# Another prelude for a fused attention and mixture-of-experts kernel: transfer order, early table loads, reordered first fills

## Chip, cores, metric

One Trainium2 chip; the kernel is one program on eight cores, each with its own inputs. The metric is the time of the slowest core in device microseconds; the median over runs counts.

## What is computed

One block of a transformer over 2048 tokens of width 128: layer norm with a modulation, attention with 16 heads, layer norm again, and a mixture of 8 experts with the best two chosen.

```python
mod = (silu(c) @ wmod).reshape(1, 6, 1, -1)          # c: 1x128, wmod: 128x768
sa, ca, ga, sb, cb, gb = (mod[:, i] for i in range(6))
ga, gb = (sign(g) * maximum(abs(g), 0.25) for g in (ga, gb))
h = layernorm(x) * (1 + ca) + sa                     # x: 1x2048x128
x = x + ga * attention(h, W_qkv, W_out)              # 16 heads of 64, softmax over 2048 keys
h = layernorm(x) * (1 + cb) + sb
x = x + gb * experts(h, Wg, W1, W2, W3)              # 8 experts, hidden 256, top 2
```

## The kernel before

Each core owns 256 query tokens, and all 2048 tokens serve it as keys and values. x lies in 16 tiles of 128 tokens, rolled so that the core's own tokens are tiles 0 and 1; tiles go by chunks of four (512 tokens), so there are four chunks. Heads go in 8 groups of two; a group's queries are 512 columns. Products of float32 accuracy are made of a rounded high part and a low part (zt_high and zt_low for the normalised keys, q_high and q_low, zv_high and zv_low, p_high and p_low).

The prelude (about the first 28 us) is what the diff touches; after it run 64 steps of scores, exponentials and values, and then the experts. All engines are programmed by hand, each with its own order of instructions and waits on semaphores:

- SP issues the input transfers in one queue (lines 380 to 399): c, the first third of wmod, x's first quarter, half of wk, two quarters of x, half of wq, x's last quarter, and then the rest of wmod, wk, wq, wv, wout and wg.
- VectorE (from line 790) clears bk_pairs, takes statistics and means of x's first quarter, and then goes through the chunks: `chunk_roots` (half variance, three newton steps after ScalarE's root) interleaved with the statistics of the next chunk (line 735), the shift (L809), and the normalised tiles that are its own (z_own for the queries, some of z_aug for the keys, L780). Then it reduces nine products of keys and queries to maxima (L823, `maximum`), writes the negative maxima (L838), and the low part of the second group's queries.
- ScalarE: silu of c, the modulation (mods), cmat_k (line 545) and cmat_v (547, 548), inverse roots by Ln (L552) and Exp (L554) in `chunk_root`, and copies out of PSUM: bk_pairs (`key_weights`, L529), qk (`query_key_weights`, L534), a_own (L568), q_high (L537), zt_high (`turned_tokens`, L575) and the staging copies of the turned chunks (`stage`, L578), the second modulation (L586 to L588), and zv_high (L597).
- GpSimd: constants, the other tiles of z_aug (L439) as each chunk's shift arrives, then four zt_low (L445), each behind one staging copy, five steps on the gates (L450 to L458), zv_low (L461), and the low part of the probabilities of steps 1 to 5 (L360); the other steps' low parts are VectorE's (L360).
- TensorE fills PSUM banks in the order of `START_FILLS`: mods, bk_first (L1077), m_first (L1083), own (L1110), bk0 (L1077), q0 (L1089), z0 (L1122), m0 (L1083), z1, mods2 (L1249, L1251), z2, z3, q1, m1. The number after a name is its bank; `fill` waits until the bank's last user was taken by ScalarE (semaphore act_took, counted in the same order) and VectorE (dve_took). z2, z3 and q1 are put between the first maxima (`BETWEEN`).

A step of the main loop makes scores (L1292 to L1294), up to four products for maxima of later groups (L1158), and the values of two steps before (L1324, L1325, L1334). The product for a maximum waits until VectorE took the maximum two before it.

The lines before the first root on ScalarE and the chunk's beginning on VectorE:

```python
            act.wait_ge(consts, CONST_EPS)
            chunk_root(0)
            act.wait_ge(zeroed, 1)
            key_weights(slice(0, 1), filled_by("bk_first")[:, 0:P], act_took)
```

Of the kernel before, what the change touches and what calls it, by code (L numbers as in the profile page):

```python
# [27 lines left out]
P = 128  # L28
# [54 lines left out]

START_FILLS = {"mods": 0, "bk_first": 4, "m_first": 5, "own": 2, "bk0": 1, "q0": 7, "z0": 0, "m0": 3, "z1": 1, "mods2": 6,
               "z2": 2, "z3": 3, "q1": 6, "m1": 7}

# [8 lines left out]
def build_program():  # L95
    nc = bass.Bass("TRN2", target_bir_lowering=False)

    def dram_in(name, shape):
        return nc.dram_tensor(name, shape, F32, kind="ExternalInput").ap()

    X = dram_in("x_dram", [P, KT, P])
    C = dram_in("c_dram", [P, 1])
# [11 lines left out]
    def sb(name, shape, dt=F32, where=ctx):  # L114
        return where.enter_context(nc.sbuf_tensor(name, shape, dt))
# [4 lines left out]
    with ctx:  # L120
# [30 lines left out]
        out_t = sb("out_t", [P, OWN])  # L151
        eps = sb("eps", [P, 1])
        rank = sb("rank", [P, QT, E])
# [225 lines left out]
        def _(sp):  # L379
            sp.dma_start(silu_c[:, 0:1], C).then_inc(c_in, 16)  # L380
            sp.dma_start(wmod[:, 0:2 * P], WMOD[:, 0:2 * P]).then_inc(wmod_in[0], 16)
            half_heads, half_groups = HEADS * DH // 2, GROUPS // 2
            wk_half = [slice(half_heads * n, half_heads * (n + 1)) for n in range(2)]
            wq_half = [slice(half_groups * n, half_groups * (n + 1)) for n in range(2)]
            sp.dma_start(x[:, 0:4, :], X[:, 0:4, :]).then_inc(x_in[0], 16)
            sp.dma_start(wk[:, wk_half[0]], WK[:, wk_half[0]]).then_inc(wk_in[0], 16)
            for n in (1, 2):
                sp.dma_start(x[:, 4 * n:4 * n + 4, :], X[:, 4 * n:4 * n + 4, :]).then_inc(x_in[n], 16)
            sp.dma_start(wq_t[:, wq_half[0], :], WQ_T[:, wq_half[0], :]).then_inc(wq_in[0], 16)
            sp.dma_start(x[:, 12:16, :], X[:, 12:16, :]).then_inc(x_in[3], 16)  # L390
            sp.dma_start(wmod[:, 2 * P:6 * P], WMOD[:, 2 * P:6 * P]).then_inc(wmod_in[1], 16)
            sp.dma_start(wk[:, wk_half[1]], WK[:, wk_half[1]]).then_inc(wk_in[1], 16)
            sp.dma_start(wq_t[:, wq_half[1], :], WQ_T[:, wq_half[1], :]).then_inc(wq_in[1], 16)
            sp.dma_start(wv[:, :], WV).then_inc(wv_in, 16)
# [118 lines left out]
        def _(act):  # L513

            act.wait_ge(c_in, 16)
            act.activation(silu_c[:, 1:2], silu_c[:, 0:1], ACT.Silu).then_inc(silu_c_ok, 1)
            act.wait_ge(silu_c_ok, 1)
            act.wait_ge(consts, 1)
            act.activation(c_wide[:, :], ones[:, :], ACT.Copy, scale=silu_c[:, 1:2]).then_inc(c_wide_ok, 1)

            def filled_by(name):
                act.wait_ge(filled, start_fills.index(name) + 1)
                return start_bank(name)
# [8 lines left out]
            def query_key_weights(pairs, bank, took):  # L532

                act.copy(qk[:, pairs, :].rearrange("p g n -> p (g n)"), bank).then_inc(took, 1)  # L534
# [10 lines left out]
            act.activation(cmat_k[:, :], spread[:, :], ACT.Copy, scale=mods[:, 1:2]).then_inc(act_took, 1)  # L545
            act.wait_ge(act_took, 1)
            act.copy(cmat_v[:, 1:P], cmat_k[:, 1:P])
            act.copy(cmat_v[:, 0:1], mods[:, 0:1]).then_inc(cmat_ok, 1)

# [9 lines left out]


            act.wait_ge(consts, CONST_EPS)
            chunk_root(0)
            act.wait_ge(zeroed, 1)
            key_weights(slice(0, 1), filled_by("bk_first")[:, 0:P], act_took)
            chunk_root(1)
            query_key_weights(slice(0, 1), filled_by("m_first")[:, 0:2 * P], act_took)
            bank = filled_by("own")
            act.activation(a_own[:, :], bank[:, 0:OWN], ACT.Identity, bias=mods[:, 0:1], scale=mods[:, 1:2]).then_inc(act_took, 1)  # L568
            chunk_root(2)
            key_weights(slice(1, 4), filled_by("bk0")[:, 0:3 * P], act_took)  # L570
            start_queries(0)
            chunk_root(3)

            def turned_tokens(n):
# [4 lines left out]

            turned_tokens(0)  # L580
            query_key_weights(slice(1, 2), filled_by("m0")[:, 0:2 * P], act_took)
            turned_tokens(1)
            stage(0)
# [11 lines left out]
            act.wait_ge(consts, 6)  # L595
            start_queries(1)
            act.copy(zv_high[:, :, :], z_aug[:, :, :]).then_inc(zv_high_ok, 1)  # L597
            query_key_weights(slice(2, 4), filled_by("m1"), act_took)
# [456 lines left out]
        def _(pe):  # L1055
# [55 lines left out]
            ins.then_inc(filled, 1)  # L1111
            scaled_weights(fill("bk0"), range(1, 4), wk, cmat_k).then_inc(filled, 1)

            def turn_tokens(n):
# [10 lines left out]
            pe.wait_ge(act_took, act_takes.index("own") + 1)  # L1125
            start_queries(0)
            pe.wait_ge(consts, 6)
            turn_tokens(0)
            bank = fill("m0")
            pe.wait_ge(act_took, act_takes.index("bk0") + 1)  # L1130
            query_key_weights(bank, range(1, 2)).then_inc(filled, 1)
            turn_tokens(1)

# [348 lines left out]
```

## Time and profile before

| | |
|---|---|
| median of 3 runs | 291.69 us (290.8 to 291.85) |
| profiled execution | 291.75 us; spans of its cores 287.7 to 290.2 us |
| busy, slowest core | PE 268.3 us (92%), VectorE 212.2 (73%), ScalarE 177.6 (61%), GpSimd 75.7 (26%) |
| chain that ended last | PE 83%, VectorE 5%, issue 4%, ScalarE 3%, DMA 2% |

The profiled core is core 3, the slowest. PE is TensorE's matmuls, PEld its weight loads, ACT ScalarE, DVE VectorE, POOL GpSimd, SPq the queue of SP. A timeline row gives when an instruction starts and how long it takes, and in brackets how long its engine stood idle before it and what ended that.

### The profile page before, as it was taken

To read this page: it belongs to the slowest core of one execution; us is meant where nothing else is said; L and a number is where in the kernel's file an instruction comes from. 1 tells how busy PE (TensorE), PEld (TensorE's weight loads), DVE (VectorE), ACT (ScalarE), POOL (GpSimd) and SP (SyncE) were. 2 spreads that over 40 slices of the span, in tenths; PEclk is the share of its full clock that TensorE was granted. 3 is DMA by queue.
4 is the path that set the end of the run, shared out by engine and by line. 5 is a ranking of instruction groups with operands and counts; after the bars stand their busy time and mean duration, and the time that the engine had idled before them with its cause. 6 is when DMAs were issued, how large, how long until landed. Compare 5 with 4: busy or idle time off the path is not lost.

```text
span 290.2 us, 5059 instructions; the slowest of 8 cores (287.7 to 290.2 us)
## 1 busy us (share of the span) xinstructions
PE 268.3 (92%) x1427; PEld 227.3 (78%) x1427; DVE 212.2 (73%) x384; ACT 177.6 (61%) x226; POOL 75.7 (26%) x85
## 2 busy tenths in 40 slices
PE   1297969999999999999999999999999999998986
PEld 1184758998878888888888888888888889996766
DVE  2589775668687758777888788888888863576871
ACT  3477725555756666656666656676566768664661
POOL 5059954481000000000000000034565791000210
PEclk9999979999999999999999999999999999999999
DMA  4950000000000000000009400000000000000000
GB/s 63 335 93 1 2 0 0 2 1 2 0 2 0 1 2 1 0 2 0 0 0 271 167 0 3 0 0 2 1 0 2 1 0 2 0 3 0 0 3 19
DMA packets 3586, 7.16 MB, mean 25 GB/s; under 512 B 588, under 2 KB 1896, under 8 KB 3176
## 3 DMA queue, kind: packets, MB, share of 16 engines
q1 hardware_dynamic: 3560, 6.84, 8.6%
q8 instruction: 13, 0.21, 0.3%
q14 instruction: 13, 0.11, 0.1%
HBM read 6.69 MB, written 0.13 MB: 24 GB/s over the span
## 4 chain that ended last, share of the span: by engine, by line
PE 83%; DVE 5%; issue 4%; ACT 3%; DMA 2%; SPq 0%; POOL 0%; DVEq 0%; ACTq 0%; POOLq 0%
PE psum L1158 11%; PE psum L1293 10%; PE psum L1292 10%; PE psum L1294 10%; PE psum L1324 10%; PE psum L1325 10%; PE psum L1334 10%; DMA x<-x_dram 2%; PE psum L1232 2%; PE psum L1089 2%; DVE max_parts L823 1%; PE psum L1220 1%; PE psum L1077 1%; PE psum L1083 1%; PE psum L1409 1%
## 5 line engine op out<-in xcount | busy, mean ns | idle before, releaser
L823 DVE TENSOR_REDUCE max_parts<-psum 128x1 f32<-128x512 f32 x128 | 87.2, 690 | 35.8 <-PE psum L1158 32.8
L649 ACT ACTIVATE probs<-psum 128x1024 f32<-128x1024 f32 x63 | 64.7, 1026 | 66.9 <-PE psum L1294 66.9
L360 DVE TENSOR_TENSOR p_low<-probs,p_high 128x1024 fp32r<-128x1024 f32 x58 | 77.9, 1344 | 8.2 <-ACT p_high L654 7.5
L654 ACT CAST p_high<-probs 128x1024 fp32r<-128x1024 f32 x63 | 66.2, 1051 | 8.8
L1292 PE MATMUL psum<-q_high,zt_high 128*128 128x512 f32 (+1 forms) x160 | 60.0, 375 | 0.0
L1293 PE MATMUL psum<-q_low,zt_high 128*128 128x512 f32 (+1 forms) x160 | 56.0, 350 | 0.0
L1294 PE MATMUL psum<-q_high,zt_low 128*128 128x512 f32 (+1 forms) x160 | 55.9, 349 | 0.0
L1158 PE MATMUL psum<-zt_high,q_high 128*128 128x512 f32 x128 | 51.4, 405 | 3.3 <-DVE max_parts L823 3.0
L1324 PE MATMUL psum<-p_high,zv_high 128*128 128x512 f32 (+1 forms) x160 | 53.8, 349 | 0.0
L1325 PE MATMUL psum<-p_high,zv_low 128*128 128x512 f32 (+1 forms) x160 | 53.7, 348 | 0.0
L1334 PE MATMUL psum<-p_low,zv_high 128*128 128x512 f32 (+1 forms) x160 | 40.4, 350 | 0.0
L487 POOL TENSOR_TENSOR w<-w,gate_rows 128x512 f32<-128x512 f32 x4 | 5.2, 1302 | 129.6 <-DVE p_low L360 129.6
L1325 PEld LDWEIGHTS psum<-p_high,zv_low 128*128 128x128 f32 x160 | 30.6, 191 | 4.2
L1324 PEld LDWEIGHTS psum<-p_high,zv_high 128*128 128x128 f32 x160 | 30.7, 192 | 3.8
L1294 PEld LDWEIGHTS psum<-q_high,zt_low 128*128 128x128 f32 x160 | 30.5, 190 | 4.0
L1293 PEld LDWEIGHTS psum<-q_low,zt_high 128*128 128x128 f32 x160 | 30.6, 191 | 3.7
L1292 PEld LDWEIGHTS psum<-q_high,zt_high 128*128 128x128 f32 x160 | 30.6, 191 | 3.6
L1158 PEld LDWEIGHTS psum<-zt_high,q_high 128*128 128x128 f32 x128 | 24.3, 190 | 9.8 <-issue 5.8
L1334 PEld LDWEIGHTS psum<-p_low,zv_high 128*128 128x128 f32 x160 | 26.9, 189 | 4.4
L499 POOL TENSOR_TENSOR w_low<-w,w_high 128x512 fp32r<-128x512 f32 x12 | 17.1, 1422 | 12.4 <-DVE p_low L360 11.5
L360 POOL TENSOR_TENSOR p_low<-probs,p_high 128x1024 fp32r<-128x1024 f32 x5 | 12.9, 2571 | 11.7 <-ACT p_high L654 11.7
L509 POOL TENSOR_SCALAR up<-up,comb 128x256 f32<-128x256 f32 x6 | 2.8, 482 | 34.9 <-DVE comb L970 34.9
(146 smaller groups left out, 284.1 us busy)
## 6 DMA issues: line engine op xcount, KB each, us to landing
w<-w_dram SPq DMA_DIRECT2D x3, 1024.0 KB, 10.6
x<-x_dram SPq DMA_DIRECT2D x4, 256.0 KB, 7.4
wk<-wk_dram SPq DMA_DIRECT2D x2, 256.0 KB, 8.1
wq_t<-wq_t_dram SPq DMA_DIRECT2D x2, 256.0 KB, 8.7
wv<-wv_dram SPq DMA_DIRECT2D x1, 512.0 KB, 10.6
wout_pairs<-wout_dram SPq DMA_DIRECT2D x2, 256.0 KB, 10.4
wmod<-wmod_dram SPq DMA_DIRECT2D x1, 256.0 KB, 8.3
wmod<-wmod_dram SPq DMA_DIRECT2D x1, 128.0 KB, 3.6
```

The source lines that it names most:

```text
L360: engine.tensor_tensor(p_low[:, s % SLOTS, :], probs[:, s % 2, :], p_high[:, s % SLOTS, :].bitcast(F32), ALU.subtract).then_inc(low_ok[by], 1)
L499: pool.tensor_tensor(low[:, cols], w[:, cols], high[:, cols].bitcast(F32), ALU.subtract).then_inc(w_split, 1)
L649: act.activation(probs[:, s % 2, :], psum[:, SCORE + 2 * (s % 2):SCORE + 2 * (s % 2) + 2, :] .rearrange("p a n -> p (a n)"), ACT.Exp, scal ...
L654: act.copy(p_high[:, s % SLOTS, :], probs[:, s % 2, :]).then_inc(high_ok, 1)
L823: dve.tensor_reduce(max_parts[:, g % 2, n:n + 1], aux_bank(work), AX_X, ALU.max).then_inc(aux_taken, 1)
L1158: pe.matmul(aux_bank(work), q_high[:, col:col + P], zt_high[:, BANK * c:BANK * (c + 1)], start=True, stop=True).then_inc(aux_filled, 1)
L1292: pe.matmul(bank, zt_high[:, keys], step_queries(q_high, s), start=True, stop=False)
L1293: pe.matmul(bank, zt_high[:, keys], step_queries(q_low, s), start=False, stop=False)
L1294: ins = pe.matmul(bank, zt_low[:, keys], step_queries(q_high, s), start=False, stop=True)
L1324: pe.matmul(sums(s), zv_high[:, tile, :], high, start=(first_of_sums(s) and i == 0), stop=False)
L1325: pe.matmul(sums(s), zv_low[:, tile, :], high, start=False, stop=False)
L1334: ins = pe.matmul(sums(s), zv_high[:, tile, :], low, start=False, stop=(last_of_sums(s) and i == len(parts(s)) - 1))
```

## The change

- x's array in DRAM is laid out by quarters, each in one contiguous piece (partition, four tiles, 128), where before a quarter was 2 KB out of each partition's 8 KB.
- wk and wq are no longer loaded in halves but as the first group (64 KB each, 512 bytes per partition) and the other seven (448 KB each). The order is now c, wmod's first part, x 0, wk first, x 1, wq first, x 2, x 3, wk rest, wq rest, wmod's rest, wv.
- ScalarE does a silu on a column of ones ahead of the wait for c, and an Ln on one ahead of the wait for the modulation, both into a new tile warm.
- ScalarE copies bk_first before the first root, and m_first before the second; bk0 is copied after the fourth root, m0 after z1; cmat_v is made after q1.
- TensorE fills q0 before bk0, and m0 after z1; bk0 and m0 wait for the second parts of wk and wq. Some banks change: z1 has 3, m0 1, z3 1.

```diff
-START_FILLS = {"mods": 0, "bk_first": 4, "m_first": 5, "own": 2, "bk0": 1, "q0": 7, "z0": 0, "m0": 3, "z1": 1, "mods2": 6,
-               "z2": 2, "z3": 3, "q1": 6, "m1": 7}
+START_FILLS = {"mods": 0, "bk_first": 4, "m_first": 5, "own": 2, "q0": 7, "bk0": 1, "z0": 0, "z1": 3, "m0": 1, "mods2": 6,
+               "z2": 2, "z3": 1, "q1": 6, "m1": 7}
...
-    X = dram_in("x_dram", [P, KT, P])
+    X = dram_in("x_dram", [KEY_CHUNKS, P, KT // KEY_CHUNKS, P])
...
-            sp.dma_start(x[:, 0:4, :], X[:, 0:4, :]).then_inc(x_in[0], 16)
-            sp.dma_start(wk[:, wk_half[0]], WK[:, wk_half[0]]).then_inc(wk_in[0], 16)
-            for n in (1, 2):
-                sp.dma_start(x[:, 4 * n:4 * n + 4, :], X[:, 4 * n:4 * n + 4, :]).then_inc(x_in[n], 16)
-            sp.dma_start(wq_t[:, wq_half[0], :], WQ_T[:, wq_half[0], :]).then_inc(wq_in[0], 16)
-            sp.dma_start(x[:, 12:16, :], X[:, 12:16, :]).then_inc(x_in[3], 16)
+            wk_part = [slice(0, P), slice(P, HEADS * DH)]
+            wq_part = [slice(0, 1), slice(1, GROUPS)]
+            sp.dma_start(x[:, 0:4, :], X[0]).then_inc(x_in[0], 16)
+            sp.dma_start(wk[:, wk_part[0]], WK[:, wk_part[0]]).then_inc(wk_in[0], 16)
+            sp.dma_start(x[:, 4:8, :], X[1]).then_inc(x_in[1], 16)
+            sp.dma_start(wq_t[:, wq_part[0], :], WQ_T[:, wq_part[0], :]).then_inc(wq_in[0], 16)
+            for n in (2, 3):
+                sp.dma_start(x[:, 4 * n:4 * n + 4, :], X[n]).then_inc(x_in[n], 16)
+            sp.dma_start(wk[:, wk_part[1]], WK[:, wk_part[1]]).then_inc(wk_in[1], 16)
+            sp.dma_start(wq_t[:, wq_part[1], :], WQ_T[:, wq_part[1], :]).then_inc(wq_in[1], 16)
             sp.dma_start(wmod[:, 2 * P:6 * P], WMOD[:, 2 * P:6 * P]).then_inc(wmod_in[1], 16)
-            sp.dma_start(wk[:, wk_half[1]], WK[:, wk_half[1]]).then_inc(wk_in[1], 16)
-            sp.dma_start(wq_t[:, wq_half[1], :], WQ_T[:, wq_half[1], :]).then_inc(wq_in[1], 16)
...
+            act.wait_ge(consts, 1)
+            act.activation(warm[:, 0:1], ones[:, 0:1], ACT.Silu)
             act.wait_ge(c_in, 16)
             act.activation(silu_c[:, 1:2], silu_c[:, 0:1], ACT.Silu).then_inc(silu_c_ok, 1)
             act.wait_ge(silu_c_ok, 1)
-            act.wait_ge(consts, 1)
             act.activation(c_wide[:, :], ones[:, :], ACT.Copy, scale=silu_c[:, 1:2]).then_inc(c_wide_ok, 1)
+            act.activation(warm[:, 1:2], ones[:, 0:1], ACT.Ln)
...
-            act.wait_ge(act_took, 1)
-            act.copy(cmat_v[:, 1:P], cmat_k[:, 1:P])
-            act.copy(cmat_v[:, 0:1], mods[:, 0:1]).then_inc(cmat_ok, 1)
...
+            act.wait_ge(zeroed, 1)
+            key_weights(slice(0, 1), filled_by("bk_first")[:, 0:P], act_took)
             act.wait_ge(consts, CONST_EPS)
             chunk_root(0)
-            act.wait_ge(zeroed, 1)
-            key_weights(slice(0, 1), filled_by("bk_first")[:, 0:P], act_took)
+            query_key_weights(slice(0, 1), filled_by("m_first")[:, 0:2 * P], act_took)
             chunk_root(1)
-            query_key_weights(slice(0, 1), filled_by("m_first")[:, 0:2 * P], act_took)
             bank = filled_by("own")
             act.activation(a_own[:, :], bank[:, 0:OWN], ACT.Identity, bias=mods[:, 0:1], scale=mods[:, 1:2]).then_inc(act_took, 1)
             chunk_root(2)
-            key_weights(slice(1, 4), filled_by("bk0")[:, 0:3 * P], act_took)
             start_queries(0)
             chunk_root(3)
+            key_weights(slice(1, 4), filled_by("bk0")[:, 0:3 * P], act_took)
...
             turned_tokens(0)
+            turned_tokens(1)
             query_key_weights(slice(1, 2), filled_by("m0")[:, 0:2 * P], act_took)
-            turned_tokens(1)
             stage(0)
...
             start_queries(1)
+            act.wait_ge(act_took, act_takes.index("mods") + 1)
+            act.copy(cmat_v[:, 1:P], cmat_k[:, 1:P])
+            act.copy(cmat_v[:, 0:1], mods[:, 0:1]).then_inc(cmat_ok, 1)
             act.copy(zv_high[:, :, :], z_aug[:, :, :]).then_inc(zv_high_ok, 1)
...
-            scaled_weights(fill("bk0"), range(1, 4), wk, cmat_k).then_inc(filled, 1)
...
             start_queries(0)
+            bank = fill("bk0")
+            pe.wait_ge(wk_in[1], 16)
+            scaled_weights(bank, range(1, 4), wk, cmat_k).then_inc(filled, 1)
             pe.wait_ge(consts, 6)
             turn_tokens(0)
+            turn_tokens(1)
             bank = fill("m0")
             pe.wait_ge(act_took, act_takes.index("bk0") + 1)
+            pe.wait_ge(wq_in[1], 16)
             query_key_weights(bank, range(1, 2)).then_inc(filled, 1)
-            turn_tokens(1)
```

## Rows read from the trace of the kernel before

**Rows 1.** Cores: span and mean granted TensorE clock of each core.

```profile
core 1: 288.7 us, clock 1.000
...
core 3: 290.2 us, clock 0.994
```

**Rows 2.** Timeline, core 3: start us, duration us, engine, line, operation, count [idle before].

```profile
32.12 4.57 POOL L461 TENSOR_TENSOR zv_low<-z_aug,zv_high 128x2048 fp32r<-128x2048 f32 x1
...
33.83 3.94 DVE L360 TENSOR_TENSOR p_low<-probs,p_high 128x1024 fp32r<-128x1024 f32 x1
...
35.93 0.28 PE L1294 MATMUL psum<-q_high,zt_low 128*128 128x256 f32 x1
...
38.62 0.77 PE L1158 MATMUL psum<-zt_high,q_high 128*128 128x512 f32 x1 [2.41 <-DVE max_parts L823]
```

**Rows 3.** The page's costliest groups: count, then busy us, mean ns, idle before.

```profile
L360 DVE TENSOR_TENSOR p_low<-probs,p_high 128x1024 fp32r<-128x1024 f32 x58 | 77.9, 1344 | 8.2 <-ACT p_high L654 7.5
```

**Rows 4.** Timeline, core 3, GpSimd at the end of the normalisation.

```profile
21.38 0.95 POOL L439 TENSOR_SCALAR z_aug<-x,rstd,shift 128x127 f32<-128x127 f32 x2 [0.53 <-DVE shift L809]
...
22.30 4.98 POOL L445 TENSOR_TENSOR zt_low<-probs,zt_high 128x512 fp32r<-128x512 f32 x4
```

**Rows 5.** Windows, core 3: stretch, busy us (count) by engine, clock, DMA share, GB/s.

```profile
38.00:40.00 2.00, 1.38 (x5) 1.32 (x6) 1.90 (x5) 0.00 (x0) 1.98 (x1) 0.62 0.00 0
```

**Rows 6.** Timeline, core 3, from c's arrival to the first newton step.

```profile
3.14 1.28 ACT L516 ACT_TABLE_LOAD   x1 [3.14 <-DMA silu_c<-c_dram]
...
8.93 0.87 DVE L735 BATCH_NORM_STATS2 stats<-x 128x6 f32<-128x128 f32 x4 [5.61 <-DMA x<-x_dram]
...
9.66 0.77 PE L1077 MATMUL psum<-cmat_k,wk 128*128 128x128 f32 x2 [3.33 <-DMA wk<-wk_dram]
...
10.37 1.28 ACT L552 ACT_TABLE_LOAD   x1 [2.69 <-DVE mv L742]
...
11.66 0.30 ACT L552 ACTIVATE log_var<-mv,eps 128x4 f32<-128x4 f32 x1
...
12.19 0.53 ACT L529 COPY bk_pairs<-psum 64x128 f32<-64x128 f32 x2
12.36 0.16 DVE L756 TENSOR_TENSOR newton<-rstd 128x4 f32<-128x4 f32 x1 [1.59 <-ACT rstd L554]
```

**Rows 7.** Windows, core 3, columns as in rows 5: 2 KB and 512-byte transfers.

```profile
8.00:10.00 2.00, 0.34 (x1) 0.37 (x2) 0.96 (x5) 0.00 (x0) 0.00 (x0) 1.00 1.00 384
...
14.00:16.00 2.00, 1.60 (x9) 1.57 (x9) 2.00 (x11) 1.28 (x4) 1.62 (x3) 1.00 1.12 164
```

**Rows 8.** Timeline of core 2: the first statistics of x's second quarter.

```profile
11.52 0.29 DVE L735 BATCH_NORM_STATS2 stats<-x 128x6 f32<-128x128 f32 x1
```

**Rows 9.** DMA issues: queue, count, KB each, us from issue to landing; timeline, SP.

```profile
wv<-wv_dram SPq DMA_DIRECT2D x1, 512.0 KB, 10.6
...
8.23 0.44 SPq L394 DMA_DIRECT2D wv<-wv_dram  x1
```

**Rows 10.** Timeline, core 3: copies of ScalarE, weight loads of TensorE, first maxima.

```profile
17.53 0.94 ACT L529 COPY bk_pairs<-psum 64x384 f32<-64x384 f32 x2
...
18.59 0.30 PEld L1083 LDWEIGHTS psum<-bk_pairs,wq_t 128*128 128x128 f32 x2 [0.27 <-issue]
...
19.45 0.53 PEld L1249 LDWEIGHTS psum<-silu_c,wmod 128*128 128x128 f32 x4
...
19.83 0.57 ACT L575 CAST zt_high<-psum 128x512 fp32r<-128x512 f32 x1
...
20.51 0.31 PEld L1158 LDWEIGHTS psum<-zt_high,q_high 128*128 128x128 f32 x2
...
21.04 0.61 ACT L578 COPY probs<-psum 128x512 f32<-128x512 f32 x1
...
21.63 5.09 DVE L823 TENSOR_REDUCE max_parts<-psum 128x1 f32<-128x512 f32 x8
```

**Rows 11.** Timeline, core 3: TensorE's pause behind the first maxima.

```profile
27.14 0.38 PE L1168 MATMUL psum<-ident,max_q 128*1 128x128 f32 x2 [1.09 <-DVE max_q L828]
```

More of the change, by code:

```diff
@@ L151, in build_program @@
         out_t = sb("out_t", [P, OWN])
-        eps = sb("eps", [P, 1])
+        eps, warm = sb("eps", [P, 1]), sb("warm", [P, 2])
         rank = sb("rank", [P, QT, E])
@@ L381, in _ @@
             sp.dma_start(wmod[:, 0:2 * P], WMOD[:, 0:2 * P]).then_inc(wmod_in[0], 16)
-            half_heads, half_groups = HEADS * DH // 2, GROUPS // 2
-            wk_half = [slice(half_heads * n, half_heads * (n + 1)) for n in range(2)]
-            wq_half = [slice(half_groups * n, half_groups * (n + 1)) for n in range(2)]
-            sp.dma_start(x[:, 0:4, :], X[:, 0:4, :]).then_inc(x_in[0], 16)
-            sp.dma_start(wk[:, wk_half[0]], WK[:, wk_half[0]]).then_inc(wk_in[0], 16)
-            for n in (1, 2):
-                sp.dma_start(x[:, 4 * n:4 * n + 4, :], X[:, 4 * n:4 * n + 4, :]).then_inc(x_in[n], 16)
-            sp.dma_start(wq_t[:, wq_half[0], :], WQ_T[:, wq_half[0], :]).then_inc(wq_in[0], 16)
-            sp.dma_start(x[:, 12:16, :], X[:, 12:16, :]).then_inc(x_in[3], 16)
+            wk_part = [slice(0, P), slice(P, HEADS * DH)]
[8 more added lines that the diff above has]
+            sp.dma_start(wq_t[:, wq_part[1], :], WQ_T[:, wq_part[1], :]).then_inc(wq_in[1], 16)
             sp.dma_start(wmod[:, 2 * P:6 * P], WMOD[:, 2 * P:6 * P]).then_inc(wmod_in[1], 16)
-            sp.dma_start(wk[:, wk_half[1]], WK[:, wk_half[1]]).then_inc(wk_in[1], 16)
-            sp.dma_start(wq_t[:, wq_half[1], :], WQ_T[:, wq_half[1], :]).then_inc(wq_in[1], 16)
             sp.dma_start(wv[:, :], WV).then_inc(wv_in, 16)
@@ L1476 @@
         rolled = np.concatenate([X[OWN * c:], X[:OWN * c]], axis=0)
-        in_maps.append({"x_dram": np.ascontiguousarray(rolled.reshape(KT, P, P).transpose(1, 0, 2)), **shared})
+        chunks = rolled.reshape(KEY_CHUNKS, KT // KEY_CHUNKS, P, P).transpose(0, 2, 1, 3)
+        in_maps.append({"x_dram": np.ascontiguousarray(chunks), **shared})
     r = run_bass_kernel_spmd(build_program(), in_maps, core_ids=list(range(CORES)))
```

## The prediction, as recorded before the changed kernel was run

> **What bounds the kernel now.** I read the spans and clocks of the cores first, then the clock and busy share by stretch, then the timeline from the first place where TensorE stands still backwards. All but the first 40 us is a TensorE stream that the diff does not touch, so the question is when that stream gets going, on the slowest core. The time is 291.75 us for the profiled execution and 290.2 us for its slowest core's span, so 1.55 us lies around the span. Core 3 has 290.2 us at a mean clock of 0.994, core 1 has 288.7 at 1.000 [rows 1]; cores 2, 4 and 6 show 0.994 too, cores 0, 5 and 7 show 1.000.
>
> In core 3 TensorE ends its last ready matmul at 35.93 + 0.28 = 36.21 and resumes at 38.62: a pause of 2.41 us [rows 2]. It waits for a maximum on VectorE, and VectorE sits in p_low from 33.83 to 37.77, 3.94 us for an operation whose mean is 1.344 [rows 2, 3]. GpSimd's zv_low runs from 32.12 to 36.69, its own 4.57 us. So p_low stood still until zv_low was done, and ended 1.08 us after it. That is a wait for a shared path into SBUF, and its end is set by GpSimd's chain: zv_low follows five gate steps, which follow four zt_low operations (22.30 to 27.28, 4.98 us), and these begin as the last z_aug of GpSimd ends (22.33) [rows 4]. Counted back, the resumption at 38.62 is GpSimd's start at 22.30 plus 16.32 us. The start of the scores is not what binds: it has the 2.41 us of the pause as slack.
>
> The Trainium skill, "SBUF — State Buffer", section on ports, says that a VectorE operation with two SBUF inputs and a GpSimd operation that reads SBUF lock a port pair against each other for a whole instruction. By that rule p_low would end one full 1.34 us after zv_low, and the row has 1.08; the sum above goes by the row.
>
> At the end of the pause comes the second cost: in 38 to 40 us core 3's TensorE is granted 0.62 of its clock [rows 5], that is, it fell from 2.4 to 1.2 GHz, after a pause. Cores 0, 1, 5 and 7 pause as long and keep 2.4 GHz. Core 3 lies 1.5 us above core 1 [rows 1], and their chains stand within 0.1 us of each other before the pause, so a fall costs about 1.5 us.
>
> **What the change does to the head of the chain.** Everything up to 22.33 hangs on VectorE's row of statistics, roots and normalisations, whose program is unchanged. Call d the time by which VectorE's first newton step (12.36 in core 3) comes earlier.
>
> Early table loads. x's first quarter is in use at 8.93; ScalarE, released by the means, loads a table from 10.37 for 1.28 us, then Ln at 11.66, and newton follows 0.70 us behind the start of Ln [rows 6]. The load moves in front of the wait for "mods". It costs nothing there: ScalarE now waits for c until 3.14 and loads silu's table only then [rows 6]; with silu's load done during that wait, both loads and the two one-column warm-ups end before the modulation is there. If that cover were gone, mods would come up to 1.28 us later, at 7.7, still before 8.93. Worth up to 1.28 us of d.
>
> The Trainium skill, "ScalarE: Activation LUTs", section on what a table load costs, counts about 1.38 us of drain on top of 1.28. By that price d could be 2.66. The rows show Ln starting 1.29 us after the load starts, so nothing but the load is to be saved here.
>
> The copy of bk_first is moved ahead of the first root. In core 3 the matmul on wk starts at 9.66 and takes 0.77, the two copies take 0.53 [rows 6]. Were wk to land no earlier, the copies would end at about 11.0, and Ln would start there: newton at 11.7, d = 0.7. The first part of wk is now 64 KB instead of 256 KB. Its rows are 512 bytes; the only row with many such packets is 14 to 16 us (wout), 164 GB/s, against 384 GB/s for 2 KB rows in 8 to 10 us [rows 7]. So 256 KB cost 0.68 us and 64 KB cost 0.40 (at the slow rate) or 0.17 (at the fast one): wk lands 0.3 to 0.5 us earlier, at 9.15 to 9.35. Then newton comes at 11.2 to 11.4, d = 1.0 to 1.15.
>
> Second quarter of x. In core 2 the first quarter is early, and the chain waits for the second until 11.52 [rows 8], with newton some 0.3 behind, 11.8. Less weight ahead of it brings this to 11.3 to 11.5. So the slowest core's newton goes from 12.36 to 11.3 to 11.5; I take 11.4, d = 0.95. x by contiguous quarters leaves packets of 2 KB per partition and their number as they are. No row shows whether a quarter read in one piece lands earlier; I bound it by a loss of 0.3 and a gain of 0.5 us and take zero, since rows read with a stride already come at 384 GB/s in rows 7. SP issues twelve DMAs up to wv before and after. The first weights pass one x quarter each, the large rests and the second part of wmod move behind all of x. The rest of wk is wanted once q0's matmuls are done, about 16.7; 1344 KB stand from behind x's first quarter (8.9) to its end, 3.5 us at 384 GB/s, so it lands near 12.4. The rests of wq and wmod are wanted at 19.9 and 20.3 (below, with d = 0.95); wv, behind both, is issued at 8.23 and takes 10.6 us, 18.8 [rows 9], so the last of them is covered by 1.5 us.
>
> **What the reordering gives back.** The copy of bk0 (0.94 us) stood ahead of the last root, where ScalarE had idle time; now it stands between that root and the first zt_high (19.83) [rows 10]. m0 only changes places with z1. So the staging copy on which the first zt_low waits starts at 21.04 + 0.94 - d and ends 0.61 later, at 22.6 - d. Before, it ended at 21.65, hidden behind z_aug's 22.33 - d; now it is late next. GpSimd starts at 22.65 - d instead of 22.30: a gain of d - 0.35 = 0.6 us, which goes on unshortened to the end of p_low. The moved cmat_v copies (0.5 us) now stand ahead of zv_high, which then ends near 28 us, against 31.5 when GpSimd needs it: nothing.
>
> TensorE's first maximum gets later too: m0 waits for bk0's copy, thus starts its weight load at 19.83 + 0.94 + 0.12 - d = 20.9 - d instead of 18.59, takes 0.3, and the second modulation takes 20.51 - 19.45 = 1.06, so the first maximum loads at 22.3 - d instead of 20.51 [rows 10]. VectorE, which before began maxima at 21.63 without a gap, begins at 22.8 - d. Its chain and the scores move by 1.2 - d = +0.2 us. That is no cost, since the pause is slack: TensorE stops at 36.4, and resumes at 38.0. The pause shrinks from 2.41 by 1.2 - 0.35 = 0.85 to about 1.6 us, whatever d is.
>
> Does the clock still fall? A pause of 1.09 us (up to 27.14) is followed by no fall on any core [rows 11], one of 2.41 us on four of eight. 1.6 us lies between. I take no fall as likeliest, because the new pause is nearer to the first.
>
> **The sum.** Slowest core without a fall: 288.7 (core 1, whose chain is within 0.1 us of the latest) - 0.6 + 1.55 = 289.65, rounded 289.7. Its bounds: d = 0.7 and d = 1.15 give 289.9 and 289.45; the unknown of the quarters, -0.5 to +0.3, widens that to 289.0 to 290.2. The median of the three runs is 291.69, that of the profiled one 291.75, so I use it as it stands.
>
> **Rivals.**
> 1. The clock still falls on a late core. For it: four of eight did, and one is enough, as the time is the slowest core's. Against it: the pause is a third shorter. Then 290.2 - 0.6 + 1.55 = 291.15. Chance 0.22.
> 2. The transfers do not do what they say: with 512-byte rows the small wk lands no earlier and x's second quarter neither. Late cores then have newton at 11.7 and core 2 at 11.8, d = 0.55, gain 0.2: 290.05 without a fall, 291.55 with one. Against it: 0.40 us is still less than 0.68. Chance 0.10.
> 3. ScalarE's queue becomes the bound. The second staging copy follows the modulation's and would end at about 23.6 - d, GpSimd wants it at 23.9 - d: 0.3 us of room. If the second modulation is a full microsecond later (m0 waiting for its weights, or TensorE still at 1.2 GHz there), 0.7 goes and the chain gains nothing: 288.7 + 1.55 = 290.25, or up to 290.8. Chance 0.10.
> 4. Slower: bk_first's copy, now ahead of the first root, makes the whole chain wait for wk. In place of the table load stands a wait for a weight transfer, at one for one. newton is at landing + 2.1, and the chain's gain is used up when newton is at 12.0, so it decides from a landing at 9.9, 0.3 after today's 9.6. If wk's rows are drawn out until 11.5, as late as x's second quarter on core 2, newton is at 13.6, GpSimd starts 1.6 us later, and with a fall of the clock as today the time is 291.75 + 1.6 = 293.35 (291.9 without). Against it: it would need 64 KB to take four times as long as 256 KB do now. Chance 0.07.
>
> **How the numbers follow.** The forecast has 0.51, the rivals 0.22, 0.10, 0.10 and 0.07. A measurement of this kernel can tell about 0.5% from no change, here 290.2 and 293.1. Faster by more: most of the forecast (0.49) and half of rival 2 (0.04), 0.53. Slower by more: 0.06. The rest, 0.41. The range takes in the forecast with its bounds and rivals 1, 2 and 3: 288.9 to 291.8, leaving out about 0.15.
>
> **What would show it.** No table load between the first means and Ln; newton at 11.3 to 11.5 in the late cores; zt_low starting right after the first staging copy and not after z_aug, near 21.7; first maximum on VectorE with idle time before it; zv_low ending near 36.1 and p_low about 1.1 behind; a pause near 1.6 us, and clocks of 1.000 on all cores. It is wrong if cores still show 0.994, if the first zt_low starts after 22.0, or if ScalarE waits for wk ahead of its first Ln.

## The result and the profile after

| | before | after |
|---|---|---|
| median | 291.85 us (7 runs) | 288.61 us (287.86 to 290.58, 7 runs) |
| ratio | 1 | 0.9906, 95% interval 0.9886 to 0.9926 |
| profiled execution | 291.75 us | 288.3 us |
| spans of its cores | 287.7 to 290.2 us | 285.5 to 286.8 us |
| cores at a mean clock of 1.000 | 4 of 8 | 8 of 8 |

The kernel became faster. Two of the seven runs before were slow ones (309.07 and 323.62 us), and the ratio, taken of the fast runs on both sides, says 0.9%, that is 2.7 us, while the two medians are 3.2 us apart. The forecast was 289.7 us, and its range began at 288.9. The median lies 1.1 us under the forecast and 0.3 us under the range; by the ratio the time would be 0.9906 x 291.75 = 289.0 us, just inside it.

The cores of the profiled execution after the change, the slowest one again core 3 [rows 1]:

```profile
core 1: 285.7 us, clock 1.000
...
core 3: 286.8 us, clock 1.000
```

The timeline of its core 3, the prelude (start us, duration us, engine, line, operation, count, idle before and releaser):

```profile
1.35 1.28 ACT L515 ACT_TABLE_LOAD   x1 [1.35 <-POOL ones L416]
...
4.08 1.28 ACT L520 ACT_TABLE_LOAD   x1
...
6.61 0.87 DVE L736 BATCH_NORM_STATS2 stats<-x 128x6 f32<-128x128 f32 x4 [3.28 <-DMA x<-x_dram]
...
8.04 0.77 PE L1078 MATMUL psum<-cmat_k,wk 128*128 128x128 f32 x2 [1.99 <-DMA wk<-wk_dram]
8.90 0.53 ACT L530 COPY bk_pairs<-psum 64x128 f32<-64x128 f32 x2 [1.98 <-PE psum L1078]
...
9.46 0.30 ACT L550 ACTIVATE log_var<-mv,eps 128x4 f32<-128x4 f32 x1
...
10.15 0.16 DVE L757 TENSOR_TENSOR newton<-rstd 128x4 f32<-128x4 f32 x1 [0.57 <-ACT rstd L552]
...
18.57 1.07 ACT L573 CAST zt_high<-psum 128x512 fp32r<-128x512 f32 x2
...
19.93 0.59 ACT L576 COPY probs<-psum 128x512 f32<-128x512 f32 x1
...
20.67 4.99 POOL L444 TENSOR_TENSOR zt_low<-probs,zt_high 128x512 fp32r<-128x512 f32 x4 [0.43 <-ACT probs L576]
20.79 5.10 DVE L824 TENSOR_REDUCE max_parts<-psum 128x1 f32<-128x512 f32 x8 [1.17 <-PE psum L1161]
...
30.48 4.58 POOL L460 TENSOR_TENSOR zv_low<-z_aug,zv_high 128x2048 fp32r<-128x2048 f32 x1
...
33.00 3.14 DVE L360 TENSOR_TENSOR p_low<-probs,p_high 128x1024 fp32r<-128x1024 f32 x1
...
36.99 0.47 PE L1161 MATMUL psum<-zt_high,q_high 128*128 128x512 f32 x1 [1.62 <-DVE max_parts L824]
```

Against [rows 6] both table loads stand in time in which ScalarE had nothing to do, and none is left behind the means. The statistics of x's first quarter start at 6.61 instead of 8.93, the first newton step comes at 10.15 instead of 12.36. GpSimd's first zt_low starts 1.63 us earlier, 0.15 us behind the end of the staging copy, and no longer at the end of z_aug [rows 4]. VectorE's first maxima have idle time before them, which they had not in [rows 10]. zv_low and p_low follow, p_low again ending 1.08 us behind zv_low (36.14 and 35.06), as in [rows 2]; TensorE's pause is 1.62 us instead of 2.41.

Windows of that core around the end of the pause, columns as in [rows 5]:

```profile
36.00:38.00 2.00, 1.00 (x7) 1.01 (x8) 1.90 (x5) 0.00 (x0) 2.00 (x1) 1.00 0.00 0
38.00:40.00 2.00, 2.00 (x17) 1.90 (x15) 1.72 (x4) 1.58 (x2) 0.38 (x1) 1.00 0.00 0
```

The clock is not lowered after it. So two things were gained: the chain is 1.63 us earlier, and no core falls back to 1.2 GHz.

### The profile page after: what moved, and what is told of

Read it like the earlier page. It is cut to its first block, busy times and chain, and to the rows that moved or that the text cites. A ratio compares the mean times of both kernels' runs of the same rounds, so it can differ in the third digit from the quotient of the medians.

```text
span 286.8 us, 5063 instructions; the slowest of 8 cores (285.5 to 286.8 us)
## 1 busy us (share of the span) xinstructions
PE 267.3 (93%) x1427; PEld 226.6 (79%) x1427; DVE 210.7 (73%) x384; ACT 178.5 (62%) x228; POOL 76.7 (27%) x85
## 4 chain that ended last, share of the span: by engine, by line
PE 87%; issue 4%; DVE 3%; ACT 3%; DMA 2%; SPq 0%; DVEq 0%; ACTq 0%
PE psum L1161 11%; PE psum L1296 10%; PE psum L1295 10%; PE psum L1297 10%; PE psum L1328 10%; PE psum L1327 10%; PE psum L1337 10%; PE psum L1090 3%; PE psum L1235 2%; DMA wk<-wk_dram 2%; PE psum L1078 2%; PE psum L1084 1%; PE psum L1223 1%; DVE max_parts L824 1%; PE psum L1121 1%
## 5 line engine op out<-in xcount | busy, mean ns | idle before, releaser
L360 DVE TENSOR_TENSOR p_low<-probs,p_high 128x1024 fp32r<-128x1024 f32 x58 | 76.1, 1313 | 8.0 <-ACT p_high L655 7.2
L498 POOL TENSOR_TENSOR w_low<-w,w_high 128x512 fp32r<-128x512 f32 x12 | 18.0, 1503 | 11.3 <-DVE p_low L360 10.3
L360 POOL TENSOR_TENSOR p_low<-probs,p_high 128x1024 fp32r<-128x1024 f32 x5 | 12.9, 2578 | 10.2 <-ACT p_high L655 10.2
## 6 DMA issues: line engine op xcount, KB each, us to landing
wv<-wv_dram SPq DMA_DIRECT2D x1, 512.0 KB, 11.3
```

The source lines that it names most:

```text
L360: engine.tensor_tensor(p_low[:, s % SLOTS, :], probs[:, s % 2, :], p_high[:, s % SLOTS, :].bitcast(F32), ALU.subtract).then_inc(low_ok[by], 1)
L498: pool.tensor_tensor(low[:, cols], w[:, cols], high[:, cols].bitcast(F32), ALU.subtract).then_inc(w_split, 1)
```

## The experiments

The names in the expectations: theory Q is that x's contiguous quarters bring the chain forward, theory P that the length of the pause at p_low decides on the clock. The first four kernels ran on one chip, with the kernel before at 291.75 us (11 runs).

**Only the quarters.** The kernel before with x's new layout, nothing else.

```diff
-    X = dram_in("x_dram", [P, KT, P])
+    X = dram_in("x_dram", [KEY_CHUNKS, P, KT // KEY_CHUNKS, P])
...
-            sp.dma_start(x[:, 0:4, :], X[:, 0:4, :]).then_inc(x_in[0], 16)
+            sp.dma_start(x[:, 0:4, :], X[0]).then_inc(x_in[0], 16)
```

> The kernel before, with x laid out by contiguous quarters and nothing else. Theory Q (a quarter read in one piece lands earlier, and that is the part of the gain that the prediction set to zero): the first statistics start between 5.7 and 6.7 us on every core instead of 5.4 to 9.0, the first newton step of the slowest core comes near 10.2 instead of 12.4, the first zt_low near 20.2, TensorE resumes near 36.5 after a pause that is still 2.4 us. So the clock may still fall: 288.1 us without a fall, 289.6 with one on a late core. Theory W (the quarters land earlier because less weight is read beside them): nothing moves, 291.7 us.

Measured: 289.16 us (288.88 to 290.18), ratio 0.992 [0.9904, 0.9936]. This one edit, which the prediction had at zero, gives most of the gain. From three to eight cores of each run still have a mean clock of 0.994. In the one profile of each, the first newton step lies at 9.68 us in the mean of the eight cores, where before it lay at 11.87. The expectation was missed on the slowest core: core 1 has its first statistics at 7.64 and its newton step at 11.06, not near 10.2; this profile is of the slowest of the six runs. Core 0, with the pause as long as before:

```profile
5.96 0.87 DVE L735 BATCH_NORM_STATS2 stats<-x 128x6 f32<-128x128 f32 x4 [2.63 <-DMA x<-x_dram]
...
9.42 0.16 DVE L756 TENSOR_TENSOR newton<-rstd 128x4 f32<-128x4 f32 x1 [0.64 <-ACT rstd L554]
...
35.51 0.71 PE L1158 MATMUL psum<-zt_high,q_high 128*128 128x512 f32 x1 [2.39 <-DVE max_parts L823]
```

**Everything but the quarters.** The changed kernel with x's old layout (the edit above, backwards).

> The changed kernel with x's old layout (2 KB out of every 8 KB), all else kept. Theory Q: the first statistics of the late cores go back to near 9 us, the slowest core's first newton step to 11.2 to 11.5, the first zt_low to 21.6 to 21.8, a pause of 1.6 us, no fall of the clock, 289.7 us, as the prediction's sum has it. Theory W: first statistics, newton (10.1 at the latest) and time as in the changed kernel, 288.6 us.

Measured: 290.0 us (289.72 to 290.19), ratio 0.9942 [0.9929, 0.9955], and 1.000 on every core of all six runs. The transfers of x, core 0: count, KB each, median us from issue to landing. First of this kernel, then of the changed kernel in its repetition below:

```profile
x<-x_dram SPq DMA_DIRECT2D x4, 256.0 KB, 7.8
```

```profile
x<-x_dram SPq DMA_DIRECT2D x4, 256.0 KB, 4.5
```

And VectorE of core 0 with the old layout, its two waits for x:

```profile
5.35 0.87 DVE L736 BATCH_NORM_STATS2 stats<-x 128x6 f32<-128x128 f32 x4 [2.03 <-DMA x<-x_dram]
...
10.92 0.17 DVE L752 TENSOR_SCALAR half_var<-mv 128x4 f32<-128x4 f32 x1 [4.21 <-DMA x<-x_dram]
```

Either the first quarter is early, and then the second keeps VectorE waiting until 9.9 to 11.5, or the first itself comes only at 8.2 to 9.1. With contiguous quarters the first is there at 5.5 to 6.3 us on all eight cores of the repetition (5.7 to 6.6 in the first profile of the changed kernel), and VectorE is past the second at 8.7 at the latest (9.2). The slowest newton step with the old layout is at 11.84, on core 4, which waits for x's second quarter until 11.50; 11.2 to 11.5 was expected.

**Only the early table loads.**

```diff
+            act.wait_ge(consts, 1)
+            act.activation(warm[:, 0:1], ones[:, 0:1], ACT.Silu)
             act.wait_ge(c_in, 16)
...
+            act.activation(warm[:, 1:2], ones[:, 0:1], ACT.Ln)
```

> The kernel before with the two warm-up activations and so the early table loads, nothing else. On cores whose first quarter is late, newton comes 1.28 us sooner (near 11.1 us); cores that wait for the second quarter (newton 11.5 to 11.8) stay, so the slowest core gains 0.6: the first zt_low at 21.7 at the latest. The pause before TensorE resumes stays 2.4 us, since scores and zv_low move together. So the time is 291.1 us with a fall of the clock on a late core, 289.6 if none falls. If pauses of this length did not cause the fall, the clock would be 1.000 on all cores or the fall would stand elsewhere.

Measured: 290.67 us (290.07 to 290.97), ratio 0.9962 [0.9947, 0.9976], between the two times on record and nearer the higher. The newton step of the slowest core comes 0.77 us earlier (12.43 to 11.66), not 1.28: on cores 1 and 6 Ln follows the means at once, but on cores 0 and 3 Ln starts by 8.02 and 7.47, and the newton step then waits for VectorE, which waits for x until 10.83 and 11.32. Core 0:

```profile
8.02 0.30 ACT L554 ACTIVATE log_var<-mv,eps 128x4 f32<-128x4 f32 x1 [1.49 <-DVE mv L744]
...
10.83 0.17 DVE L753 TENSOR_SCALAR half_var<-mv 128x4 f32<-128x4 f32 x1 [2.91 <-DMA x<-x_dram]
11.17 0.16 DVE L758 TENSOR_TENSOR newton<-rstd 128x4 f32<-128x4 f32 x1
```

**zv_low ahead of the gate's steps.** In the changed kernel, GpSimd does zv_low as soon as zv_high is there; the five steps on the gates go between its later p_low operations.

```diff
-            pool.wait_ge(act_took, act_takes.index("mods2") + 1)
-            pool.tensor_scalar(sign, gate, 0.0, 2.0, ALU.is_ge, ALU.mult).then_inc(gate_steps, 1)
...
             for s in POOL_LOW:
                 low_part(pool, "pool", s)
+                for k in {2: (0, 1), 3: (2, 3), 4: (4,)}.get(s, ()):
+                    gate_step(k)
```

> The changed kernel, with GpSimd's zv_low ahead of the five gate steps, and these put between its later p_low operations (two behind that of step 2, two behind step 3, one behind step 4). Theory P (TensorE's pause is VectorE's p_low waiting for the end of zv_low): zv_low starts with the end of zv_high near 27.1 us and ends at 31.7, before p_low begins at 33.0; p_low takes 1.3 us instead of 3.1, and the pause of 1.6 us is gone or under 0.3: 287.0 us, 1.6 less than the changed kernel. Rival (the pause is due to VectorE's queue of maxima, and p_low's length only fills it): the pause stays over 1 us and the time within 0.4 us of 288.6.

Measured: 286.76 us (286.36 to 287.09), ratio 0.9835 [0.9819, 0.985]. Timeline of core 3:

```profile
27.12 4.60 POOL L466 TENSOR_TENSOR zv_low<-z_aug,zv_high 128x2048 fp32r<-128x2048 f32 x1 [1.54 <-ACT zv_high L606]
...
32.95 1.21 DVE L360 TENSOR_TENSOR p_low<-probs,p_high 128x1024 fp32r<-128x1024 f32 x1
...
35.17 0.40 PE L1169 MATMUL psum<-zt_high,q_high 128*128 128x512 f32 x1
```

zv_low ends at 31.72, before p_low begins, and p_low takes 1.21 us instead of 3.14. Behind it TensorE does not pause at all: the next product for a maximum (the last line), whose counterpart in the changed kernel comes at 36.99 behind the pause, follows without idle time. That p_low only waited for zv_low is thereby shown. The Trainium skill, "SBUF — State Buffer", section "SBUF: two separate sides", has such a VectorE operation and GpSimd take a shared port pair for a whole instruction each, while the other waits. The traces agree on the wait; the operation then ends 1.08 us behind zv_low, and not the 1.21 that it takes alone.

Four kernels then ran on another chip, where every kernel, that of before too (296.02 us), had a lower mean clock on nearly all cores. In the profiles it fell also far from the pause (to 0.93 to 0.96 on core 0 between 150 and 250 us). Only ratios and the order of events are used from there, and all but the second kernel were run again below.

**The first root ahead of bk_first's copies** (the five lines of ScalarE in their old order, in the changed kernel), **the old order of the fills** (bk0 ahead of q0, m0 ahead of z1, the old banks; the diff shows ScalarE's part), **a longer pause** (one gate step twice), and **three edits together** (zv_low first, root first, old order of the fills).

```diff
-            act.wait_ge(zeroed, 1)
-            key_weights(slice(0, 1), filled_by("bk_first")[:, 0:P], act_took)
             act.wait_ge(consts, CONST_EPS)
             chunk_root(0)
+            act.wait_ge(zeroed, 1)
+            key_weights(slice(0, 1), filled_by("bk_first")[:, 0:P], act_took)
```

> The changed kernel with one move taken back: ScalarE takes the first root ahead of the copies of bk_first again. Theory K (those copies, which wait for the modulation and for wk, are what the first root waits for now that its statistics are early): in late cores Ln starts with the means, at 8.0 instead of 9.46, and newton comes 0.3 behind the second quarter's first statistics, 9.5 to 9.6 instead of 10.15; the chain and the time gain 0.6: 288.0 us, pause and clocks as in the changed kernel. Rival (the second quarter alone holds newton): nothing moves, 288.6 us.

```diff
-            start_queries(0)
-            chunk_root(3)
             key_weights(slice(1, 4), filled_by("bk0")[:, 0:3 * P], act_took)
+            start_queries(0)
+            chunk_root(3)
```

> The changed kernel with the order of bk0, q0, m0 and z1, and their banks, as in the kernel before, on TensorE and ScalarE; transfers, tables and the other moves kept. Theory G (the moved copies are what the change gives back, 0.6 us of GpSimd's chain and 1.4 us of the start of the scores): newton as in the changed kernel (10.1 at the latest), the first zt_low 0.55 earlier, right behind z_aug; scores 1.4 earlier; the resumption 0.6 earlier, after a pause that is 2.4 us again. The clock then falls again (0.994) on some cores of most runs: 288.0 us where it doesn't on a late core, 289.5 where it does, so a median of about 289. Rival (the fills' order only fills idle time): zt_low and scores stand as in the changed kernel, 288.6 us, clocks 1.000.

```diff
             pool.tensor_tensor(gate, size, sign, ALU.mult).then_inc(gate_steps, 1)
+            pool.wait_ge(gate_steps, 5)
+            pool.tensor_scalar(size, size, TOP, None, ALU.max)
```

> The changed kernel with one repeated gate step (an operation of 0.85 us whose result nothing reads) on GpSimd ahead of zv_low. Theory P with the clock: zv_low and the resumption come 0.9 to 1.0 us later, the start of the scores does not move, the pause is 2.5 us, and the clock falls on some cores again (mean 0.994): 289.6 us without a fall on a late core, up to 291.1 with one. Rival (the falls hang on something else in the old prelude): the pause grows the same, but all cores keep 1.000, 289.6 us in all runs.

> The kernel with zv_low ahead of the gate steps, and with the first root ahead of bk_first's copies and the old order of bk0, q0, m0 and z1. If theories P, K and G hold and add up, the start of the scores is what is left to bind: it comes 0.6 (root) and 1.4 us (fills) earlier than in the kernel with zv_low first, 25.7 us at the latest instead of 27.64, no pause over 1 us, clocks 1.000: 284.8 us. If the chain of zv_high and zv_low binds again, the gain ends at about 1 us: 285.8 us.

Measured ratios, in this order: 0.9851 [0.9815, 0.9887], 0.9889 [0.9865, 0.9914], 0.9933 [0.9902, 0.9963], 0.9771 [0.9734, 0.9808]. With the old order of the fills zt_low follows the newton step about 10.0 us later instead of 10.5, but the pause is back at 2.35 us on core 0 and its clock falls right behind it, as on two other cores of the eight (windows of core 0, that kernel):

```profile
34.00:36.00 2.00, 0.73 (x5) 0.73 (x6) 1.90 (x5) 0.00 (x0) 2.00 (x1) 1.00 0.00 0
36.00:38.00 2.00, 2.00 (x13) 1.96 (x13) 1.71 (x3) 1.31 (x2) 0.64 (x1) 0.68 0.00 0
38.00:40.00 2.00, 2.00 (x10) 1.55 (x8) 0.69 (x1) 0.75 (x1) 1.10 (x1) 0.50 0.00 0
```

So the reordering is a loss of half a microsecond on GpSimd's chain, and it shortens the pause. Whether that pays in time is not shown by this kernel: its ratio of 0.9889 lies between the two of the changed kernel, 0.9906 and 0.9874.

The last four ran on one chip whose kernel before had 291.67 us (12 runs).

> The changed kernel once more, beside the three below and the kernel before on one chip. Theory Q and P (contiguous quarters bring the first root forward by about 2.2 us, and the shorter pause at p_low keeps the clock up): ratio near 0.990, slowest newton between 9.9 and 10.4, zt_low 20.4 to 20.9, pause 1.6 us and a granted clock of 1.000 on every core.

Measured: 288.11 us (287.71 to 288.82), ratio 0.9874 [0.9851, 0.9898]; 1.000 on every core of all six runs, newton between 8.86 and 9.56, and the latest zt_low at 20.11, both earlier than expected. The ratio came out a little lower than 0.9906, the intervals meet. The profile of this one had its slowest newton step at 9.56 and 287.71 us, that of the first series 10.15 and 288.3: 0.59 us apart in both. In these two executions what the start of the latest core gains, the whole gains too.

> The changed kernel with ScalarE's first root ahead of the copies of bk_first. Theory H (the copies hold the first root, since they wait for wk's first part or for cmat_k): the first root follows half_var at once (newton 0.35 us behind half_var, where the changed kernel has 0.9), the start of the scores comes 0.2 to 0.5 us earlier and the time falls by as much, to a ratio 0.001 to 0.0015 under that of the changed kernel. Rival (the first root isn't on the way; bk_first is taken later and its copies set q0 and the weights behind): no change beyond 0.1 us, or a later start.

Measured: 287.38 us (287.32 to 287.81), ratio 0.9849 [0.9825, 0.9872], 0.73 us under the changed kernel beside it: more than the 0.2 to 0.5 expected. The intervals of the two ratios overlap, their runs hardly (287.71 is the lowest of the one, 287.81 the highest of the other). Core 0 of the changed kernel (repetition), and core 4 with the root first:

```profile
7.29 0.38 DVE L743 BATCH_NORM_AGGREGATE mv<-stats 128x2 f32<-128x6 f32 x4
...
8.30 0.53 ACT L530 COPY bk_pairs<-psum 64x128 f32<-64x128 f32 x2 [1.11 <-PE psum L1078]
8.86 0.30 ACT L550 ACTIVATE log_var<-mv,eps 128x4 f32<-128x4 f32 x1
...
9.56 0.17 DVE L757 TENSOR_TENSOR newton<-rstd 128x4 f32<-128x4 f32 x1 [1.41 <-ACT rstd L552]
```

```profile
7.24 0.38 DVE L743 BATCH_NORM_AGGREGATE mv<-stats 128x2 f32<-128x6 f32 x4
7.71 0.30 ACT L550 ACTIVATE log_var<-mv,eps 128x4 f32<-128x4 f32 x1 [0.97 <-DVE mv L743]
...
8.24 0.53 ACT L530 COPY bk_pairs<-psum 64x128 f32<-64x128 f32 x2
8.41 0.16 DVE L757 TENSOR_TENSOR newton<-rstd 128x4 f32<-128x4 f32 x1 [0.32 <-ACT rstd L552]
```

The means are there at nearly the same time (7.67 and 7.62), and the newton step comes 1.15 us earlier when the root does not wait for a matmul on cmat_k and its copies. In the mean of the eight cores it comes at 8.40 us instead of 9.27 and zt_low 0.74 us earlier.

> Root first, the order of the fills of the kernel before, and zv_low ahead of the gate's steps, all three in the changed kernel. If their gains are in series: scores from 24.3 to 25.8 us in the slowest core, the pause at p_low near 0.5 us, span about 282.8 and time about 284.8 us, ratio 0.974 to 0.979. If something else of the start bounds (q_high or the key chunks), the gain over zv_low alone (0.9835) is under 1 us: ratio above 0.980.

Measured: 284.79 us (284.56 to 285.21), ratio 0.9758 [0.9734, 0.9782], spans 282.0 to 283.4 us in its profile. That is the time expected if the gains add up; this kernel is the fastest, 3.3 us under the changed one beside it. Its zv_low on core 3 runs from 25.74, its scores start at 26.25, a little later than expected, and behind p_low TensorE does not pause. No run has zv_low first with the old order of the fills alone, so the shares of root and fills in this sum are not shown one by one.

> The changed kernel with one step of the gate done twice ahead of zv_low, so that the pause lengthens from 1.6 to about 2.6 us and nothing else changes. Theory P (the length of the pause decides whether the clock falls, and a fall costs 1.5 us): the granted clock falls on some cores of most runs (mean 0.994 to 0.995 on those), their spans are 1.2 to 1.7 us longer than those of the cores without it, and the time is 1.0 us above the changed kernel where no late core falls and 2.5 us where the slowest does: 289.6 to 291.1. Rival (the pause has no part in it): every clock 1.000 and 289.6.

Measured: 290.19 us (289.81 to 291.15), ratio 0.9946 [0.9923, 0.997]. Cores of the profiled execution, and then core 0's windows behind its pause of 2.59 us:

```profile
core 0: 287.8 us, clock 0.994
core 1: 287.0 us, clock 1.000
core 2: 287.4 us, clock 0.994
```

```profile
36.00:38.00 2.00, 1.36 (x7) 1.36 (x8) 1.90 (x5) 0.00 (x0) 2.00 (x1) 0.78 0.00 0
38.00:40.00 2.00, 2.00 (x11) 1.90 (x10) 1.17 (x2) 1.50 (x2) 0.00 (x1) 0.50 0.00 0
```

One more operation of 0.85 us on GpSimd costs 2.1 us. Over the seven runs, 21 core spans with a clock of 1.000 have a mean of 287.00 us, 1.09 above the changed kernel's 285.91, and 35 with a lowered one 288.05 us: a fall costs a further 1.05 us, less than the 1.2 to 1.7 expected.

## Why the prediction was right, and where it was off

**What bounds the kernel.** It held at each link. The first zt_low sets zv_low's end, zv_low's end sets p_low's, and p_low's sets TensorE's resumption: 16.32 us from zt_low to the resumption before, 36.99 - 20.67 = 16.32 after. The zv_low experiment cuts the middle link, and the pause goes and the time falls with it.

**The step that failed: d, by its term for x's contiguous quarters.** It was bounded by a loss of 0.3 and a gain of 0.5 us and taken at zero, "since rows read with a stride already come at 384 GB/s". Measured by itself the term is 2.2 us at the newton step (11.87 to 9.68 in the mean of the cores), and with the rest of the change in place still 1.6 to 1.8 (11.05 to 9.44 and 9.27 in the two profiles of the changed kernel). So d was 12.36 - 10.15 = 2.21 us in the slowest core instead of 0.95, and the upper bound was wrong, not only the value. The 384 GB/s of [rows 7] are what the engines carried in two microseconds. They don't say which of the outstanding transfers was finished by then, and VectorE waits for one of them. The statistics of the eight cores before began anywhere from 5.4 to 9.0 us; a spread of 3.6 us for the same 256 KB at the same place in the queue was the row to weigh, and the prediction used it only for which quarter is late.

Of the other terms of d, one held and one did not. Without the quarters that kernel ran in 290.0 us beside the 289.65 of the sum. The three cores whose first quarter is latest (8.8 to 9.1) used wk from 9.06 to 9.35 and had newton at 11.17 to 11.46, near the forecast. But the slowest, core 4, waits for the second quarter, and less weight ahead of it did not bring that to 11.3 to 11.5: its newton step is at 11.84, where the latest before is at 12.43. That is 0.59 us, less than the lower bound of 0.7. In the mean of the cores newton moved by 0.82 us (11.87 to 11.05), and the table loads alone moved it as far (to 11.06), so in these single profiles the smaller weight transfers and the moved copy together gain nothing at this step.

**What the reordering gives back.** Forecast d - 0.35 for GpSimd; measured 22.30 - 20.67 = 1.63 = d - 0.58. bk0's copy moved in front of zt_high cost what was said (newton to zt_high 7.47 before, 18.57 - 10.15 = 8.42 after, 0.95 more). The other 0.23 are 0.15 more between the starts of zt_high and of the staging copy (1.21 before, 19.93 - 18.57 = 1.36 after), and 0.10 between that copy's end and zt_low (0.15, taken at 0.05). The start of the scores moved from 28.52 to 27.69, by 1.38 - d for a forecast 1.2 - d, and was no cost either way.

**The pause and the clock.** Forecast about 1.6 us whatever d is, and no fall: 1.62 us, and no core's clock fell. That it is the pause and not the earlier start is shown from two sides. The quarters alone start just as early, keep 2.4 us and fall; lengthening only the pause to 2.6 us brings the fall back. Counted by cores and runs, over both series in which the kernel before has 291.7 us and the first runs of the changed kernel: with 2.4 us, 120 of 184 spans of the kernel before show the fall; with 2.6 us 35 of 56; with 1.6 us none of 104 in the changed kernel, none of 48 with strided quarters and none of 40 with the root first. The length of the pause is read in the one profiled execution of each kernel, the clock in all. Its price was read as 1.5 us from two cores; over the runs it is 289.47 - 288.15 = 1.3 us before and 1.05 with the longer pause.

**The sum with measured terms.** 288.7 - 1.63 + 1.55 = 288.6 us; the profiled execution has 288.3. Over the 23 runs before and 13 after of the same series, the mean of the slowest core's span went from 290.19 to 287.02 us, 3.2 us. Cores whose clock had not fallen went from 288.15 to 285.94: 2.2 us are the earlier chain. The other 1.0 us is the fall: before, the slowest core was one that had fallen in 22 of 23 runs. The two parts have different sources. With the quarters alone the cores whose clock had not fallen are already at 286.07 us (17 spans), 0.13 above the changed kernel, and the first zt_low is no later (19.56 us in the mean of the cores; 20.03 and 19.74 in the changed kernel). So beside the quarters the other edits together bring the chain hardly any further; what they add is that no clock falls.

**Early table loads.** The 1.28 us of load stand behind the means on no core, and by themselves they gave 0.77 us in the slowest. The Trainium skill, "ScalarE: Activation LUTs", section "What ACT_TABLE_LOAD costs", has about 2.66 us for a switch to another set, the drain included. No run here shows more than the load.

**The rivals.** The clock still falls: refuted. Transfers that don't do what they say: refuted, and from the other side. ScalarE's queue as the bound: the first zt_low now waits for it, as the forecast itself had it, but the second staging copy, which the rival named, held nothing up, as the four zt_low run through in 4.99 us (4.98 before). The fourth, bk_first's copies in front of the first root: the mechanism is there and costs 0.7 us of the gain, though its case, a time above that of before, did not come. The wait on core 3 was for wk, as it said; on core 0 it was for cmat_k and the matmul behind it. The list of what would show the forecast wrong had named it: "if ScalarE waits for wk ahead of its first Ln". The prediction's sum contained the wait, with newton at wk's landing + 2.1 (8.04 + 2.11 = 10.15), but compared it with the table load only, and not with a root that waits for nothing.

**What stays open.** Why a quarter in one piece lands earlier. The layout changes which addresses a core reads and also how eight cores' reads meet; no run separates these, nor does one try another piece size. Nor is it shown why some cores fall after the same pause and others don't, or what the order of the fills is worth by itself.

## What to carry to other kernels

A bandwidth in a window says nothing about when one transfer lands: where the first instructions of a kernel wait for an input, compare its landing over all cores, and lay each piece that is waited for by itself in one contiguous block. Where a pause of TensorE is followed by a lower clock on some cores, a reorder that costs on another chain may pay by shortening the pause (here argued from the clocks, not measured by itself); but look first whether the pause can be removed, here by moving the long GpSimd operation away from the VectorE operation that it blocks. An early warm-up of a table frees the root only if nothing that waits for other data is put in front of it.

## What the hardware showed that was not expected

- Transfers of 256 KB of x, the same 2 KB per partition, took 6.9 to 8.5 us from issue to landing (median of the four, over the eight cores) when read from 8 KB rows, and 4.9 to 6.7 us when each lay in one piece and nothing else was changed. The first use of x, 5.4 to 9.0 us before, then spread from 5.1 to 7.6 over the cores, and from 5.7 to 6.6 with the whole change (5.4 to 7.1 in the kernel with the root first).
- With a pause of 2.4 us, the clock falls on some cores and not on others in the same execution, 65% of them; lengthening it to 2.6 us did not raise that share (63%). At 1.6 us it never fell in 192 core spans.
- One GpSimd operation over 2048 elements per partition (4.58 us) held one VectorE operation of 1.21 us for 1.9 us in the changed kernel (3.14 - 1.21) and 2.7 us before (3.94 - 1.21).
